# Two transformer units in one step, the second half a step behind the first

## The edit

Early steps keep their order. Late steps have a function of their own on each engine. In it the second unit's attention of pair n, and its MLP of pair n-1, come half a step after the first unit's; its projection, residual and moments fall into the next step. The gathered rows have two buffers, and the gathers of step i+1 are issued during step i. The copies of the indices are gone: the DMAs read `gidx` and `sidx` directly. GpSimd's second root of a step moves between the scatters. In the next stage the loop of four passes is written out as eight straight steps.

```diff
-        xe = early([P, EP, XW])
+        xe = [early([P, EP, XW]) for _ in range(2)]
 # GpSimd
-                    def experts(i):
...
-                        if i:
-                            scatter(i - 1, 0)
-                        for n in range(EP):
-                            gather(n)
-                        if i:
-                            scatter(i - 1, 1)
-                        if HALF + i + 1 < FR:
-                            front_late(HALF + i + 1)
-                        if i:
-                            for n in range(EP, EPT):
-                                scatter(i - 1, n)
+                    def step_late(n):
+                        i = n - HALF
                         if i:
                             scatter(i - 1, 0)
+                            rstd2(n - 1, 1)
+                            scatter(i - 1, 1)
+                            scatter(i - 1, 2)
+                        gathers(i + 1)
                         if i:
+                            scatter(i - 1, 3)
+                        if n < FR:
+                            rstd2(n, 0)
+                            for f in fronts(n + 1):
+                                front_late(f)
...
 # TensorE
+                    def step_late(n):
+                        att, i = n < FR, n - HALF
...
+                        turn2(n - 1, 0)
+                        if i:
+                            project(n - 1, 1)
+                        hidden(n - 1, 0)
                         if att:
+                            if i:
+                                pe.wait_ge(s["ye"], i)
+                            values(n)
+                            expert_rows(i)
+                            scores(n, 0)
+                        hidden_out(n - 1, 0)
                         if att:
+                            expert_hidden(i)
+                            prob_turn(n, 0)
+                            pe.wait_ge(s["xout"], 2 * n - 2)
+                            queries(n, 1)
+                            attention(n, 0)
+                            pe.wait_ge(s["eh"], i + 1)
+                        turn2(n - 1, 1)
                         if att:
+                            pe.wait_ge(s["v_sb"], n + 1)
+                            expert_turn(i)
+                            project(n, 0)
+                        hidden(n - 1, 1)
                         if att:
+                            expert_down(i)
+                            for k, f in enumerate(fronts(n)):
+                                turn1(f, k)
+                            scores(n, 1)
+                        hidden_out(n - 1, 1)
                         if att:
+                            prob_turn(n, 1)
+                            if n + 1 < FR:
+                                pe.wait_ge(s["xl1"], n + 2)
                                 pe.wait_ge(s["xout"], 2 * n - 1)
+                                queries(n + 1, 0)
+                            attention(n, 1)
...
 # ScalarE
+                    def step_late(n):
+                        att, i = n < FR, n - HALF
+                        affine2(n - 1, 0)
+                        for half in range(2):
+                            hidden(n - 1, 0, half)
                         if att:
+                            values(n)
+                            expert_rows(i)
+                            probs(n, 0)
+                            expert_gates(i)
+                        affine2(n - 1, 1)
                         if att:
+                            expert_turned(i)
+                        for half in range(2):
+                            hidden(n - 1, 1, half)
+                        if att:
                             for k, f in enumerate(fronts(n)):
                                 front(f, k)
+                            probs(n, 1)
+                            expert_out(i)
...
 # VectorE
+                    def step_late(n):
+                        att, i = n < FR, n - HALF
...
+                        if i:
+                            attended(n - 1, 1)
+                            residual(n - 1, 1)
+                            moments(1)
                         if att:
+                            for f in fronts(n):
+                                z1_late(f)
+                            largest(n, 0)
+                        if i:
+                            z2_late(n - 1, 1)
+                        result(n - 1, 0)
                         if att:
+                            turned(n, 0)
+                            sums(n, 0)
+                            expert_products(i)
+                            heads_of(n, 1)
+                            attended(n, 0)
+                            residual(n, 0)
                             moments(0)
+                            if fronts(n + 1):
+                                stats(n + 1, rows_of)
+                            largest(n, 1)
+                            z2_late(n, 0)
+                        result(n - 1, 1)
                         if att:
+                            turned(n, 1)
+                            sums(n, 1)
+                            if n + 1 < FR:
+                                heads_of(n + 1, 0)
...
 # the next stage, all engines
-                with engine.Fori(2, HALF // 2 - 2) as r:
-                    for m in range(2):
-                        step(Step(2 * r + m, m, r))
-                for i in range(HALF - 4, HALF + 2):
+                for i in range(4, HALF + 2):
                     step(Step(i, i % 2, i // 2))
```

More of the change, by code:

```diff
@@ L406, in carry_wait, with gathers @@
                         pool.tensor_tensor(carrier[:, n:n + 1], carrier[:, EPT:EPT + 1], carrier[:, EPT:EPT + 1], ALU.add)
[L408 to L411, removed]
+                    def gathers(i):
+                        if i >= HALF:
+                            return
+                        if i == 0:
+                            pool.wait_ge(s["idx"], 1)
+                            for k in range(2):
+                                pool.wait_ge(xn_out[k], xn_sent(HALF - 2 + k))
+                            pool.wait_ge(w_out, 32 * HALF)
+                            carry_wait(0)
+                        if i > 1:
+                            pool.wait_ge(s["ye"], i - 1)
+                        for j in range(EP):
+                            at = EP * i + j
+                            pool.indirect_dma_start(out=xe[i % 2][:, j, :], out_offset=None, in_=xw[:, :],
+                                                    in_offset=bass.IndirectOffsetOnAxis(ap=gidx[:, at:at + 1], axis=0),
+                                                    bounds_check=TOK - 1).then_inc(rows_in[j], 16)
                     def scatter(i, n):
                         half = slice(n % 2 * CAP, (n % 2 + 1) * CAP)
+                        at = EPT * i + n
+                        if n == 0:
+                            pool.wait_ge(s["ye"], i + 1)
                         if i or n:
@@ L465, in _ @@
                                 pool.tensor_tensor(W1[:, m * C:(m + 1) * C], W1[:, m * C:(m + 1) * C], ident, ALU.add)
+                        if n == HALF - 1:
+                            gathers(0)
                         for g in range(2):
                             norm2(n, g)
[L468 to L474, removed]
+                    for f in fronts(HALF):
+                        front_late(f)
+                    for n in range(HALF, FR + 1):
+                        step_late(n)
                     pool.wait_ge(added, 16 * EPT * HALF)
@@ new lines, in attention_weights, with queries, values @@
+                    def attention_weights(n):
+                        return [W0[:, n // HALF, j * C:(j + 1) * C] for j in range(4)]
+                    def queries(n, g):
+                        for j in range(2):
+                            last = pe.matmul(pb[4 + g][:, j * S:(j + 1) * S], attention_weights(n)[j],
+                                             ring[:, n % RING, g * S:(g + 1) * S], start=True, stop=True)
+                        last.then_inc(s["qk"], 1)
+                    def values(n):
+                        for t in range(2 * TPU):
+                            last = pe.matmul(pb[7][:, t * C:(t + 1) * C], ring[:, n % RING, t * P:(t + 1) * P],
+                                             attention_weights(n)[2], start=True, stop=True)
+                        last.then_inc(s["v"], 1)
@@ new lines, in turn2, with hidden @@
+                    def turn2(p, g):
+                        pe.wait_ge(s["z2"], 2 * p + g + 1)
+                        for t in range(TPU):
+                            last = pe.transpose(pb[6][:, g * S + t * P:g * S + (t + 1) * P], z2[:, g, t, :], ident)
+                        last.then_inc(s["zT2"], 1)
+                    def hidden(p, g):
+                        pe.wait_ge(s["xl2"], 2 * p + g + 1)
+                        for f in range(FC):
```

(197 more changed lines are left out.)

379 lines of the change are left out of this document (66 added, 313 removed).

## What the kernel has to compute

```python
x = L0_attn_x                              # 32 sequences of 256 tokens, 128 channels
xn = _layernorm(x)
s = two_transformer_layers(xn)             # each: LN, 2-head attention, residual, LN, MLP 128-512-128, residual
g = silu(moe0(xn))                         # 64 experts, top 8, at most 64 tokens each, and a shared expert
x = x + s * g
xn = _layernorm(x)
s = linear_attention(xn)                   # 16 heads of 8
g = silu(moe1(xn))                         # 32 experts, top 1, and a shared expert
return x + s * g
# one layer:
xl = _ln(x); q, k, v = xl @ wq + bq, xl @ wk + bk, xl @ wv + bv      # rotary on q, k
x = x + softmax(q @ k.T) @ v @ wo
hid = _ln(x) @ w1 + b1
x = x + (hid * sigmoid(1.702 * hid)) @ w2
```

## The kernel as it stood

| what | before |
|---|---|
| time, median of 3 | 1303.0 us (1299.35 to 1305.27) |
| span of the profiled execution | 1298.7 us |
| busy in 400 to 500 us (late steps) | TensorE 92.67, weight load 71.46, VectorE 67.24, ScalarE 63.55, GpSimd 49.39 us |
| granted TensorE clock, 400 to 760 us | 1.00 |
| busy in 900 to 1000 us (next stage) | TensorE 86.91, weight load 68.30, VectorE 85.69, ScalarE 76.84, GpSimd 62.62 us |

### One profiled run, no edit

How to read it: one execution, slowest core, us unless ns; L and a number is a source line. 1 busy time by engine, 2 the same in 40 slices (tenths; PEclk the granted TensorE clock), 3 DMA queues, 4 the chain that set the end, 5 groups by cost and what they waited for, 6 DMA issues and landing times. The chain is left out here.

```text
span 1298.7 us, 26388 instructions
## 1 busy us (share of the span) xinstructions
PE 1144.1 (88%) x8336; PEld 930.2 (72%) x8336; DVE 934.3 (72%) x3368; ACT 834.0 (64%) x1979; POOL 671.1 (52%) x1153
## 2 busy tenths in 40 slices
PE   5999999999999999999999985888898898599993
PEld 3787787777777777777777763677676676499993
DVE  4787876877767677676766635888888888477873
ACT  3677767556465665756666643787777877467771
POOL 4767773221212545545455542566656654447875
PEclk9999999999999999999999986999999999799997
DMA  4453343331120121222222114334344343356761
GB/s 151 142 179 104 115 147 121 95 117 60 69 108 28 41 46 36 40 48 38 44 42 44 38 13 115 101 131 140 116 138 138 124 141 108 102 169 220 236 224 52
DMA packets 131721, 133.67 MB, mean 103 GB/s; under 512 B 17654, under 2 KB 110685, under 8 KB 131600
## 3 DMA queue, kind: packets, MB, share of 16 engines
q1 hardware_dynamic: 116176, 103.25, 25.3%
q0 software_dynamic: 14848, 26.77, 7.3%
q10 hardware_dynamic: 576, 2.15, 0.4%
HBM read 67.89 MB, written 62.13 MB: 100 GB/s over the span
## 5 line engine op out<-in xcount | busy, mean ns | idle before, releaser
L1098 DVE TENSOR_REDUCE nmx<-ps 128x2 f32<-128x512 f32 x128 | 82.3, 685 | 82.2 <-PE ps L610 82.2
L840 ACT ACTIVATE pr<-ps,nmx 128x256 f32<-128x256 f32 x256 | 117.6, 472 | 28.4 <-DVE nmx L1098 28.4
L828 ACT ACTIVATE big<-ps,BHS 128x256 f32<-128x256 f32 x256 | 107.0, 470 | 43.3 <-PE ps L588 42.3
L598 PE MATMUL ps<-W,big 128*128 128x128 f32 x1024 | 131.2, 282 | 0.0
L598 PEld LDWEIGHTS ps<-W,big 128*128 128x128 f32 x1024 | 119.5, 192 | 14.2 <-ACT big L828 10.3
L588 PE MATMUL ps<-big,W 128*128 128x256 f32 x512 | 127.5, 393 | 1.3 <-ACT big L833 1.3
L2217 POOL DMA_INDIRECT out<-X,io x96 | 104.1, 1084 | 28.2 <-issue 28.2
L588 PEld LDWEIGHTS ps<-big,W 128*128 128x128 f32 x512 | 94.1, 194 | 18.8 <-ACT big L833 8.1
L420 POOL DMA_INDIRECT ffn<-big,si x64 | 93.7, 1464 | 18.0 <-issue 18.0
L379 POOL TENSOR_TENSOR big<-big,EPS 128x2 f32<-128x2 f32 x32 | 8.8, 276 | 164.1 <-DVE big L1134 164.1
L1106 DVE COPY pT<-ps 128x512 f32<-128x512 f32 x128 | 82.2, 683 | 4.4 <-PE ps L619 4.2
(11 more groups left out here) (307 smaller groups left out, 3316.0 us busy)
## 6 DMA issues: line engine op xcount, KB each, us to landing
srt<-big SPq DMA_DIRECT2D x16, 1584.0 KB, 6.4
X<-srt SPq DMA_DIRECT2D x24, 800.0 KB
big<-we SPq DMA_DIRECT2D x16, 768.0 KB, 7.1
big<-we SPq DMA_DIRECT2D x16, 384.0 KB, 3.5
X<-srt SPq DMA_DIRECT2D x24, 256.0 KB
big<-x SPq DMA_DIRECT2D x32, 128.0 KB, 2.7
xw<-X SPq DMA_DIRECT2D x32, 128.0 KB, 2.0
ffn<-big SPq DMA_DIRECT2D x32, 128.0 KB, 2.1
```

The lines of the kernel that those rows point to most:

```text
L598: last = pe.matmul(pb[4 + g][:, t * C:(t + 1) * C], hT[:, g, f, t * P:(t + 1) * P], W0[:, lf, 1024 + f * C:1024 + (f + 1) * C], start=(f = ...
L828: act.activation(hT[:, g, f, :], pb[2 * g + half][:, f % 2 * S:(f % 2 + 1) * S], ACT.Silu, bias=BHS[:, lf, f:f + 1], scale=GELU).then_inc( ...
L840: last = act.activation(pr[:, g, h, t, :], pb[2 * g + h][:, t * S:(t + 1) * S], ACT.Exp, bias=nmx[:, g, h * TPU + t:h * TPU + t + 1], accu ...
L1098: last = dve.tensor_reduce(nmx[:, g, h * TPU:(h + 1) * TPU], pb[2 * g + h].rearrange("p (t k) -> p t k", t=TPU), X_AXIS, ALU.max, negate=True)
```

## Measured

The kernel now needs 0.55% less time.

The kernel after took 1294.95 us (median of 11 runs, 1293.06 to 1299.25), the kernel before 1301.83 us over 11 runs (1299.35 to 1308.56): a ratio of 0.9945, with a 95% interval of 0.9931 to 0.9960, or about 7 us less. (Ratios here are worked out over all runs of both kernels and are not the quotient of the two medians.) The profiled execution of the kernel after spans 1293.9 us.

The account below looks back on a forecast made before the run. In late steps no engine was full and TensorE, the busiest, lost time to its order of work; VectorE's sequencer and work bound the next stage's loop. 1303 - 8 + 3 - 8 = 1290 us, range 1268 to 1308.

Parts of the forecast that it names:

- Faster by over 0.5%: Whole kernel: outcome given a chance of 0.66, against 0.20 for within 0.5% and 0.14 for slower.
- The term for the written-out loop: Next stage: eight loop steps of 20.35 us become straight steps of 19.41 us, 0.94 us less each, about -8 us.
- VectorE's sequencer and work make the chain there: Next stage's loop: VectorE's sequencer and its work form the chain, given with straight steps 0.94 us shorter than loop steps.
- The term for the late steps: Sixteen late steps: staggering the units nets -0.5 us a step, -8 us in all.
- two old waits of TensorE: Late steps: waits of 1.42 and 0.95 us, which the new order fills with the other unit's matmuls.
- new waits for the exponentials: Late steps: TensorE waits for ScalarE's exponentials twice more, about 0.5 us each for each of two heads.
- The bound of 2.37 us: Late steps: the most that staggering could win back per step, 38 us over 16 steps.
- The cost of four table loads in place of two: Late steps, ScalarE: mixing Exp and Silu doubles loads of 1.28 us, mostly in time in which it waits anyway.
- The root behind the scatters: Late steps, GpSimd: drains can hold roots, delaying VectorE; each step 1 us longer, 1314 us; no separate chance given.
- The +3 us for the second unit's chain running on alone at the end: End of the late steps: the second unit's chain runs on alone, costing 3 us once.

## Review

### Why the prediction was right about the time and half wrong about its sum

The main cause of the measured outcome is the second, small part of the change: the eight steps of the stage after the layers that were a hardware loop are written out. With that alone the kernel took 1296.19 us against 1302.57, a ratio of 0.9952 (0.9931 to 0.9973); with the new order of the late steps alone it took 1304.94 us, a ratio of 1.0007.

The forecast was 1290 us: 1303, less 8 for the late steps, plus 3 for the end of their stage, less 8 for the loop. Only the last term came. That the time, 1294.95 us, lies in the range of 1268 to 1308 says little, as the kernel before lies in it too. The forecast drop of 13 us came out as 7, and the miss is no larger because two wrong terms, -8 and +3, pulled against each other, which is luck. "Faster by over 0.5%", given a chance of 0.66, came out on the border: 0.55%, with an interval of 0.40 to 0.69%.

- **The term for the written-out loop (8 steps at 0.94 us, 8 us) was right.** A step fell from 20.38 us (mean of the eight) to 19.35: 8.2 us in the traces. In time the written-out loop alone gave 6.4 us, with an interval of about 3.5 to 9.

- **Its reason, that VectorE's sequencer and work make the chain there, was incomplete.** Working out the address at which VectorE writes its count was not the cost: with a fixed address there the loop steps kept 20.35 to 20.44 us. What costs is a collision of VectorE and GpSimd. VectorE's copy of indices releases GpSimd, and VectorE itself goes on to a long normalisation (0.99 us, two inputs from SBUF). In straight steps GpSimd's tiny addition begins 0.01 us ahead of that normalisation; in the loop it begins 0.07 us behind (in every second step 0.3 us), waits for it (0.94 us instead of 0.19), and everything that follows on GpSimd is 1.05 us later, until its product of 1.27 us holds up a small subtraction of VectorE for a microsecond more. Straight steps with GpSimd delayed by one extra addition of 0.2 us took 20.36 us, seven of eight; loop steps with the copy one reciprocal earlier took 19.28 and 19.42 us, and the whole kernel 0.9936 of its time. The Trainium skill, "SBUF — State Buffer", section "SBUF: two separate sides", says that a VectorE operation with two SBUF inputs and a GpSimd operation that reads SBUF shut each other out, and that whichever starts first keeps the shared ports for its whole length. The trace agrees: the addition of 0.19 us took 0.94 us behind a normalisation of 0.96. What in the loop makes GpSimd those 0.08 to 0.35 us later (its waits on registers, the branch) was not taken apart.

- **The term for the late steps (-0.5 us a step, -8 us) was wrong: it is +0.05 us a step, 22.66 against 22.61.** It set two old waits of TensorE, 1.42 us for the second normalisation and 0.95 us before the first attention, 2.37 us together, against about 2 us of new waits for the exponentials; that makes 0.37 us, which it put at 0.5. The step that failed is the win: it took both waits as filled with the other unit's matmuls. With the exponentials cut to one column, a late step took 22.61 us in the old order and 21.63 in the new one, so the new order wins 0.98 us a step and not 2.37. With the exponentials whole it took 22.66, so they cost 1.03 us and not 2. Win and price cancel.

- **Where the win went.** The idle time of the weight loads tells the same. Before the transposes of the normalised rows it went from 1.42 us a step to 0.77, because both units now wait 0.38 us where one had waited, and before the attentions from 1.14 to 0.76: 1.02 us won. Before the transposes of the probabilities it rose from 0.39 to 1.65 us. The bound of 2.37 us was also too high to begin with, since it took gaps of the weight loads for free time while matmuls still ran into them: in the matmul rows the two old waits were 14.3 and 8.8 us over 14 steps, 1.65 us a step. These rows are not exact either, as their ends are modelled: by them the waits fell to 0.72 us a step (10.1 us over 14), and the step got no shorter.

- **Why the exponentials cost something in the new order only:** with both units in step, one unit's matmuls stood between the other's scores and its transposes, 4.28 us in the kernel before:

```profile
566.45 0.73 PEld L610 LDWEIGHTS ps<-qk 64*128 64x128 f32 x8 [0.33 <-issue]
...
570.73 0.90 PEld L619 LDWEIGHTS ps<-CST,pr 128*128 128x128 f32 x8
```

  Half a step apart, each unit's softmax stands alone. In the second unit TensorE now has only the MLP output between scores and transposes, 2.85 us with the scores themselves (measured with the exponentials cut), and reaches the transposes after 3.58 us, when the first exponentials are there. Waits for the exponentials now stand before the transposes of both units.

- **The cost of four table loads in place of two was rightly put at almost nothing.** With Silu in place of Exp, so that no tables are loaded, the step kept 22.66 us. The Trainium skill, "ScalarE: Activation LUTs", section "What ACT_TABLE_LOAD costs", gives about 1283 ns for a load and 1380 ns for a drain with it at every switch; this trace shows loads of 1.28 us that begin 0.01 to 0.03 us after the activation before them, and where work was ready the next activation began 0.01 to 0.06 us behind them; no such drain shows.

- **The root behind the scatters, named as the strongest way to a slower kernel (1 us a step), did wait,** but harmlessly: GpSimd stood 1.80 us before it, and it was done 0.21 us before VectorE, then at work on the maxima, could take it up (581.51 against 581.72). VectorE waited for such a root once in 14 steps.

- **The +3 us for the second unit's chain running on alone at the end did not come.** The new order by itself measured 1.0007 (0.9992 to 1.0022), or -1 to +3 us in all for all that it does. In the traces the way from the last early step to the first weight load of the next stage took 416.93 us with the new order alone and 416.33 before, 0.6 us more, and the sixteen late steps at 0.05 us each account for that.

### What to carry to other kernels

Staggering two chains pays only if each chain's own latency still finds that much foreign work between its links: compare the time from producer to consumer (here 3.58 us) with the work that the new order leaves in between, link by link, before counting an old wait as won. Count the waits of both chains: one wait of 1.42 us became two of 0.38. A gap of the weight loads is not yet free TensorE time, and the matmul rows are modelled; to price a wait, cut the work that it waits for, in the old order and in the new. When a loop step is slower than the same step written out, look for two engines whose order at a shared resource has flipped; moving one small instruction ahead may give back as much as unrolling.

### What the runs showed of the hardware that was not expected

A scatter that GpSimd issues by an indirect DMA is held by VectorE's normalisation, too. In the ten traces 97 of them begin while a normalisation runs (835 to 1030 us), and each ended 0.96 to 1.02 us after the end of that normalisation: 935.53 + 1.82 against 935.42 + 0.95 with the loop, 932.24 + 1.24 against 931.52 + 0.99 straight, 929.21 + 1.80 against 929.07 + 0.96 in the loop with the early copy. Those that begin outside one take 0.97 to 1.10 us, but for one of 1.22. A difference of 0.08 us in when GpSimd is ready thus becomes 1.05 us, because it decides behind how many normalisations it stands: the straight step's addition and scatter wait for one in all, the loop step's for two.
